# Value projection into the bank of the weighted sums, and three of four weighted-sum blocks in the fourth round of their own couple

## The edit

The value projection writes O_BANK in place of X_BANK and stands behind the query projection instead of ahead of the row maxima of round 3; ACT empties it behind the query. Its waits change with it: it now waits for the copy of the weighted sums before (`o_copied`), and the query projection waits for the denominators' transpose (`l_turned`) in place of the value's copy. The third weighted-sum block of a couple moves from the second round of the next couple to the fourth round of its own. Three places in the tail are moved as well: the output projection's first half is no longer split, the fourth context score comes with the third, and DVE's centring of context scores is one step earlier.

```diff
 # ACT
-                act.activation(V[:, c % 2, :, :].rearrange("p t c -> p (t c)"), ps[:, X_BANK, :], ACT.Copy)\
+                act.activation(V[:, c % 2, :, :].rearrange("p t c -> p (t c)"), ps[:, O_BANK, :], ACT.Copy)\
                    .then_inc(v_done, 1)
...
                     fill.upto(n + 1)
-                    if c + 1 < COUPLES:
-                        v_out(c + 1)
                     exps(c, 2)
                     if c + 2 < COUPLES:
                         q_out(c + 2)
+                    if c + 1 < COUPLES:
+                        v_out(c + 1)
                     fill.upto(n + 2)
 # DVE, tail
                 yield 5
                 centre(0)
+                centre(1)
                 yield 6.5
-                centre(1)
+                centre(2)
                 yield 7
                 sums(0)
-                centre(2)
                 centre(3)
 # PE, tail
                     out_rows(1, range(PAIRS // 2))
-                    yield 1
                     out_rows(2, range(PAIRS // 2))
...
                 yield 6
                 scores_of(2)
-                yield 7
                 scores_of(3)
 # PE, couples
                 if c == 1:
                     pe.wait_ge(q_lo, 1)
-                elif c == 2:
-                    pe.wait_ge(v_done, 1)
-                elif c >= 3:
+                elif c >= 2:
                     pe.wait_ge(q_lo, c)
                 project(c, 1).then_inc(k_ready, 1)
 
             def q_proj(c):
                 pe.wait_ge(k_cut, c + 1)
-                if c >= 2:
-                    pe.wait_ge(v_done, c)
+                if c >= 3:
+                    pe.wait_ge(l_turned, c - 2)
                 project(c, 0).then_inc(q_ready, 1)
 
             def values(c):
                 g, i = c // PAIRS, c % PAIRS
                 l, b = layer_of(g), batch_of(g)
                 pe.wait_ge(wvo_loaded, 16 * (l + 1))
-                if c == 0:
-                    pe.wait_ge(q_lo, 2)
-                elif c == 1:
-                    pe.wait_ge(k_cut, 3)
-                else:
-                    pe.wait_ge(l_turned, c - 1)
+                if c == 1:
+                    pe.wait_ge(v_done, 1)
+                elif c >= 2:
+                    pe.wait_ge(o_copied, c - 1)
                 for t in range(TB):
-                    mm = pe.matmul(ps[:, X_BANK, t * C:(t + 1) * C], hT[:, tokens_of(b, t)], of_v(l, i), start=True,
+                    mm = pe.matmul(ps[:, O_BANK, t * C:(t + 1) * C], hT[:, tokens_of(b, t)], of_v(l, i), start=True,
                                    stop=True)
                 mm.then_inc(v_ready, 1)
...
             def weighted(c, s):
                 if s == 0:
-                    pe.wait_ge(v_done, c + 1)
-                    if c >= 1:
+                    pe.wait_ge(v_done, min(c + 2, COUPLES))
+                    if c == COUPLES - 1:
                         pe.wait_ge(o_copied, c)
...
             def denominators(c):
                 pe.wait_ge(p_sum, c + 1)
                 if c + 3 < COUPLES:
                     pe.wait_ge(k_cut, c + 4)
                 elif c + 3 == COUPLES:
                     pe.wait_ge(q_lo, COUPLES)
-                elif c + 2 == COUPLES:
-                    pe.wait_ge(v_done, COUPLES)
                 else:
-                    pe.wait_ge(l_turned, COUPLES - 1)
+                    pe.wait_ge(l_turned, c)
...
                     if c >= 1:
-                        weighted(c - 1, 2)
                         denominators(c - 1)
                         weighted(c - 1, 3)
                     fill.upto(n + 1)
                     if c + 1 < COUPLES:
-                        values(c + 1)
                         row_max(c + 1, 3)
                     scores(c, 2)
                     if c + 2 < COUPLES:
                         q_proj(c + 2)
                     if c + 1 < COUPLES:
+                        values(c + 1)
                         turn_max(c + 1)
                     fill.upto(n + 2)
                     scores(c, 3)
                     if c + 2 < COUPLES:
                         row_max(c + 2, 0)
                     weighted(c, 0)
                     weighted(c, 1)
+                    weighted(c, 2)
                     fill.upto(n + 3)
                 fill.upto(39)
-            weighted(COUPLES - 1, 2)
             denominators(COUPLES - 1)
             weighted(COUPLES - 1, 3)
```

## What the kernel has to compute

```python
h = _ln(x, g1, be1)
# _attn(h, h, ...): 16 heads of 64, n = m = 512
q = (x @ Wq).reshape(b, n, HEADS, DHEAD)
k = (ctx @ Wk).reshape(b, m, HEADS, DHEAD)
v = (ctx @ Wv).reshape(b, m, HEADS, DHEAD)
scale = DHEAD ** (-0.5)
sim = jnp.einsum('bihd,bjhd->bhij', q, k) * scale
attn = jax.nn.softmax(sim, axis=-1)
out = jnp.einsum('bhij,bjhd->bihd', attn, v).reshape(b, n, INNER)
x = out @ Wo + bo + x
# then the cross-attention to the context, and
x = a * jax.nn.gelu(gate, approximate=False) @ W2 + b2 + x
```

## Baseline

| | before |
|---|---|
| time, median of 3 runs | 1047.1 us (1046.24 to 1049.09) |
| the profiled execution | 1047.41 us, span 1045.7 us |
| PE busy | 982.0 us (94%) |
| PEld busy | 577.8 us (55%) |
| DVE busy | 646.4 us (62%) |
| ACT busy | 582.9 us (56%) |
| POOL busy | 613.2 us (59%) |
| chain that ended last | PE 69%, DVE 11%, ACT 10%, POOL 5%, issue 3%, DMA 1% |
| from 200 to 1000 us: PE busy | 772.41 us of 800 |
| from 200 to 1000 us: DVE busy | 520.96 us of 800 |
| granted TensorE clock, mean | 0.99 |

### One profiled run, no edit

How to read it: one execution, slowest core, us unless ns; L and a number is a source line. 1 busy time by engine, 2 the same in 40 slices (tenths; PEclk the granted TensorE clock), 3 DMA queues, 4 the chain that set the end, 5 groups by cost and what they waited for, 6 DMA issues and landing times.

```text
span 1045.7 us, 17518 instructions
## 1 busy us (share of the span) xinstructions
PE 982.0 (94%) x6788; PEld 577.8 (55%) x6788; DVE 646.4 (62%) x1306; ACT 582.9 (56%) x878; POOL 613.2 (59%) x522
## 2 busy tenths in 40 slices
PE   8899998699899999999999999999999999999978
PEld 5655545455465655556555665554655566555545
DVE  4766661457656586676766558567586655856452
ACT  3465645355856557654575646766456664665422
POOL 5224232166676587685767567768576656674621
PEclk9899999989999999999999999999999999999999
DMA  3230101000022000011001200000000100000000
GB/s 91 71 115 19 50 18 41 1 2 1 1 71 72 1 1 1 1 41 41 1 1 40 71 1 1 1 1 1 1 2 1 31 1 1 2 1 12 1 1 11
DMA packets 14082, 21.42 MB, mean 20 GB/s; under 512 B 1840, under 2 KB 11664, under 8 KB 13328
## 3 DMA queue, kind: packets, MB, share of 16 engines
q1 hardware_dynamic: 12848, 19.77, 6.3%
q10 hardware_dynamic: 1056, 0.52, 0.2%
q0 software_dynamic: 96, 0.00, 0.1%
HBM read 17.67 MB, written 0.52 MB: 17 GB/s over the span
## 4 chain that ended last, share of the span: by engine, by line
PE 69%; DVE 11%; ACT 10%; POOL 5%; issue 3%; DMA 1%; SPq 0%; POOLq 0%; DVEq 0%; ACTq 0%
PE ps L1983 12%; PE ps L1966 11%; PE ps L1942 4%; PE ps L1928 4%; PE ps L1633 4%; ACT xhat L668 3%; PE ps L1895 3%; ACT room L922 2%; PE ps L1770 2%; POOL rstd L455 2%; PE ps L1733 2%; PE ps L1501 2%; DVE stats L1004 2%; PE ps L1489 2%; PE ps L1464 2%
## 5 line engine op out<-in xcount | busy, mean ns | idle before, releaser
L1300 DVE TENSOR_REDUCE mcol<-ps 128x2 f32<-128x1024 f32 x192 | 233.6, 1217 | 147.5 <-PE ps L1942 146.3
L922 ACT ACTIVATE room<-ps 128x1024 f32<-128x1024 f32 x192 | 196.6, 1024 | 181.1 <-PE ps L1971 95.3
L585 POOL TENSOR_TENSOR Psum<-Psum,room 128x1024 f32<-128x1024 f32 x94 | 223.4, 2376 | 36.2 <-ACT room L922 32.9
L1983 PE MATMUL ps<-room,V 128*32 128x512 f32 x1536 | 193.3, 598 | 0.0
L581 POOL TENSOR_TENSOR Psum<-room 128x1024 f32<-128x1024 f32 x48 | 113.6, 2366 | 130.7 <-PE ps L2004 101.6
L1966 PE MATMUL ps<-QK,KD 64*128 64x512 f32 x576 | 101.5, 430 | 5.7 <-ACT room L922 4.7
L1966 PE MATMUL ps<-QK 64*128 64x512 f32 x576 | 103.7, 410 | 0.0
L1942 PE MATMUL ps<-QK 64*128 64x512 f32 x384 | 83.7, 430 | 1.5 <-DVE QM L1304 0.9
L1983 PEld LDWEIGHTS ps<-room,V 128*32 128x32 f32 x1536 | 40.2, 109 | 70.0 <-issue 61.5
L1966 PEld LDWEIGHTS ps<-QK 64*128 64x128 f32 x576 | 50.9, 185 | 38.6 <-issue 29.4
L707 ACT ACTIVATE room<-ps 128x1024 f32<-128x1024 f32 (+2 forms) x48 | 42.4, 883 | 51.8 <-PE ps L1489 51.7
(11 more groups left out here) (244 smaller groups left out, 1908.1 us busy)
## 6 DMA issues: line engine op xcount, KB each, us to landing
wraw<-in_w_attn SPq DMA_DIRECT2D x3, 1024.0 KB, 5.9
wx<-in_w_cross SPq DMA_DIRECT2D x3, 1024.0 KB, 7.7
room<-in_w_attn SPq DMA_DIRECT2D x3, 1024.0 KB, 5.8
wc<-in_w_ctx SPq DMA_DIRECT2D x3, 768.0 KB, 5.8
wf<-in_w_ff SPq DMA_DIRECT2D x3, 768.0 KB, 5.7
QK<-hTl SPq DMA_DIRECT2D x32, 64.0 KB, 2.0
wqk<-in_w_qk SPq DMA_DIRECT2D x8, 129.0 KB, 2.2
wf<-in_w SPq DMA_DIRECT2D x1, 768.0 KB, 7.4
```

The costliest lines, as they stand in the source:

```text
L585: ins = pool.tensor_tensor(Psum[:, :, :], Psum[:, :, :], Pt[:, c % 2, s, :, :], ALU.add)
L922: act.activation(Pt[:, c % 2, s, :, :], ps[:, S0:S0 + 2, :], ACT.Exp, scale=SCALE).then_inc(s_exp, 1)
L1300: dve.tensor_reduce(mcol[:, :, t], ps[:, M0:M0 + 2, :], X, ALU.max, negate=True).then_inc(d_max, 1)
L1983: mm = pe.matmul(ps[own, O_BANK, :], V[:, c % 2, s, own], Pt[:, c % 2, s, j // 2, :], start=s == 0, stop=s == TB - 1)
```

## Forecast, written ahead of the run

PE, nearly full, was taken to bound the kernel, with DVE's chain also binding mid-couple. 0.45 us over 47 couples, 21 us, less about 11 of removed waits, made some 10 us slower: 1057 us, range 1040 to 1069.

## Timing with the edit

The edit cost 2.0% of the run time.

| | before | after |
|---|---|---|
| time, median | 1046.96 us (1046.24 to 1049.09, 4 runs) | 1069.91 us (1068.09 to 1072.21, 4 runs) |
| ratio | | 1.0203, 95% interval 1.0186 to 1.022 |
| span of the profiled execution | 1045.7 us | 1066.3 us |
| PE busy | 982.0 us (94%) | 982.2 us (92%) |
| DVE busy | 646.4 us (62%) | 643.3 us (60%) |

The account below looks back on a forecast made before the run.

Parts of the forecast that it names:

- The block: Middle of a couple: moving the 0.88 us weighted-sum block uncovers DVE's work; averaging 0.45 us over 47 couples, 21 us slower.
- The bank: Value and query projections: waits for the denominators' transpose and the value's copy go, 12 us at most, about 11 counted.
- The tail: Couples with tail work: lose less where PE has filler, about as much where two centrings precede DVE's last reduction; no separate size.
- A premise that was wrong: Kernel before, middle of a couple: the turn hangs on DVE's last row maximum, ending at 716.87, turn starting at 716.95.
- A gain that was not there: Ahead of round 3's scores: the value projection covers the exponential, gaining about 0.3 us in a couple.

## Looking back

### Why the prediction was wrong: right way, half the size

The change made the kernel slower, 1.0203 (1.0186 to 1.022), and the main cause is the weighted-sum block that moved out of the middle of the couple, where it had covered work of the other engines that TensorE now waits for. Moved alone in the kernel before, it gave 1.0211; put back in the changed kernel, it gave 1.0004. The prediction expected 1057 us, and 1069.91 us were measured.

A couple here is one pass of the loop, over two heads; there are 48, and eight of them are a half. The cut of the key is VectorE's step that leaves the low part of the key projection and frees its bank.

**The block: right in kind, in size partly by luck.** The prediction said that the block had covered VectorE's work between the cut of the key and the last row maximum, that in the fourth round it lies bare on TensorE, and that this costs 0.45 us in an average couple, 21 us in all. Alone it measured 2.11%, 22 us of 1047. In the changed kernel's trace TensorE waits 12.1 us at the denominators for the key's cut, a wait that the kernel before does not have and that goes when the block is put back, and 18.2 us at the turn of the maxima (TensorE's transpose of them) for the last row maximum (12.9 us with the tail's moves undone), against 2.0 us. Two things are uncovered. One is VectorE's chain from the cut to the turn: with 0.87 us of it left out of each couple the changed kernel fell from 1069.91 to 1049.59 us, most of it in the couples with tail work. The other is the hand-over of the key's bank ahead of the cut: in a couple without tail work TensorE stood 0.74 us there, VectorE itself stood 0.67 us for ScalarE's copy, and the shorter chain left 0.63 of the 0.83 us that such a couple had lost. The agreement of 21 and 22 us is partly luck: the 0.45 us was an estimate of the average with no sum over couples behind it, it counted the two centrings of the tail in, and it had a gain of 0.3 us taken off that did not come.

**The bank: right beside the block.** The prediction took off 11 us for the removed waits for the denominators' transpose and the value's copy. With the block moved, the bank took the ratio from 1.0211 to 1.0107, 11 us (with the tail as before). Without the block it took off only 6.5 us of 1047, since TensorE came earlier to waits for VectorE's row maxima. The Trainium skill, page "Perfetto Trace Analysis", section "Matmuls", says that independent groups should rotate through different PSUM banks so that emptying one overlaps the next group's matmuls. The value projection in the bank of the weighted sums, with its new place and waits, agrees: 0.9938 alone.

**The tail: the step that failed.** The prediction named the two centrings in passing, inside the average of 0.45 us, and gave the three moves of the tail no term of their own. They cost 10 us: with them undone the changed kernel ran at 1.0107 in place of 1.0203. The couples of the fourth half show where, in the changed kernel with and without them: the first takes 19.66 in place of 18.99 us, the second 17.35 in place of 16.61, the third 18.89 in place of 18.13. The unsplit output projection takes from the first couple the 1.98 us of TensorE work that stood between the last weighted sums and the row maximum of round 3; the early centring puts 1.32 us more of VectorE's work ahead of the last row maximum in the second. In both TensorE then stands at the turn, 0.40 and 0.78 us. In the third, TensorE stands 1.47 us in place of 0.41 for POOL's normalisation of the context scores. That the three moves cost 10 us is measured; the share of each is read from the traces and was not measured by itself. In the order block, bank, tail the measured terms are 22 - 11 + 10 = 21 us, where the prediction had 21 - 11 = 10. Measured one on top of the other they must add up to the whole; in another order they differ, as the bank's 6.5 us alone and the tail's 7 us without the block show.

**A premise that was wrong, without changing the sum.** The prediction said that in the kernel before the turn already hung on VectorE, because the last row maximum ended at 716.87 and the turn began at 716.95. With the chain 0.87 us shorter the kernel before kept its time, 0.9992 (0.9977 to 1.0008), and the turn its distance of 5.31 us from the weighted sums. TensorE's own queue reached the turn at that same moment; VectorE was only just covered. Two things that end together look like a cause in one trace.

**A gain that was not there.** The prediction took off 0.3 us a couple because the value projection would cover the exponential ahead of the scores of round 3. Those scores do start closer behind the turn, 0.24 us in place of 0.39. But the row maximum behind them starts 1.18 us after the turn in place of 1.19: by the program it needs VectorE's build of the maxima, which follows the turn. So a couple without tail work lost 0.83 us (12.20 to 13.03) and not 0.6, and it lost the same, 12.20 to 13.04 us, where the block moved and the value projection stayed in its old place.

### What to carry to other kernels

Before moving work out of a stretch, measure how much of it another engine's chain needs as cover: here a block of 0.88 us was free where it stood, and moving it to where TensorE alone sets the pace cost 22 us over 47 couples. Count every moved item against that same chain, also those that only regroup filler: three small moves in the tail cost 10 us, nearly as much as the new bank brought. To learn whether a chain binds or merely ends at the same time, shorten it: the same 0.87 us was worth 20 us in one order of the program and nothing in the other. Then see stretch by stretch what came back: in the couples without tail work it was only 0.2 of 0.83 us, as the rest was a wait for another hand-over.

### What was not expected of the hardware

That single couples run at a lower clock while the mean of an execution stays at 0.99: in the profiled execution of the kernel before with the shorter VectorE chain, two couples were 1.5 us longer because the granted clock of TensorE was 0.55 and 0.52 for some 3 us each, and in the changed kernel with the block put back it was 0.58 for 4.03 us, 0.6 us after TensorE had stood still for 2.31 us. Such a stretch can be taken for an effect of an edit.

Otherwise the regularity helped: couples of the same kind repeat to a few hundredths of a microsecond from half to half (the tail-free ones of the kernel before took 12.19, 12.18, 12.20 and 12.21 us), so differences of 0.3 us in a single couple could be read although whole runs of the kernel before scattered from 1045.67 to 1052.97 us.
